# Square root and a VectorE reciprocal in the norms, and attention denominators inverted on VectorE, in a graph network kernel

## The chip, the cores and the metric

The kernel runs on one core of a Trainium2 chip. A core has TensorE (matmuls; PE in the profile, PEld its weight loads), VectorE (DVE), ScalarE (ACT), GpSimd (POOL) and SyncE (SP), which run side by side and wait for each other on semaphores. The metric is the device time of one launch in microseconds, as a median of several runs. The kernel before takes 5458.76 us (three runs, 5454.02 to 5467.08).

## The reference, cut to what matters

```python
h = relu(_layernorm(x)); x = x + gat(h)        # two attention layers, 4 heads
h = relu(_layernorm(x)); x = x + lanczos(h)    # three products with the weighted adjacency
h = relu(_layernorm(x)); x = x + sage(h)       # three aggregations, each with its own layer norm
h = relu(_layernorm(x)); x = x + edge_conv(h)  # gather, relu, scatter, then a layer norm

def _layernorm(x, eps=1e-05):
    return (x - mean) / sqrt(var + eps)        # over the 128 features of a node
# attention: alpha = w / max(denom[dst], 1e-16), w = exp(e - max)
# sage: prelu(layer_norm(h @ Ws + mean_of_neighbours @ Wn + b))
```

There are 3125 nodes with 128 features and 100,000 edges.

## The kernel before, in words

The features lie on the 128 partitions and the nodes along the free axis, padded to NP = 3136 columns. Element-wise work is cut into 7 chunks of 448 columns (`chunk`, CH = 7, CW = 448), the attention into 4 quarters of 784 columns (`wide`, AQ = 4). The order on each engine is written out by hand; nothing is scheduled by a planner, and an engine takes its instructions in that order. A mean over features is a matmul with a matrix of 1/128, so mean and variance stand in PSUM (`big[:, b, :]`, chunk b in bank b), already spread over all partitions.

Stages in order of time: norm 0, while SyncE clears the edge matrices in HBM; building the edge matrices (POOL scatters, 784 of them); masks and maxima; attention of layer 0; turning the weights; attention of layer 1; norm 1 and three aggregations with the weights (matmuls over 25 row tiles, `aggregate`); norm 2 and three sage layers, each an aggregation and its own norm; norm 6 and the 120 rounds of messages; norm 7 and the output.

`layer_norm(k)` stands once for each engine. TensorE makes means, VectorE subtracts them (L1496), ScalarE squares (L1197), TensorE makes variances. ScalarE then takes the logarithm of all seven chunks out of PSUM (L1202), waits for the last, and takes exp(-0.5 x) of each (L1205). VectorE multiplies a chunk as soon as its exponential is done (L1502; in norm 7 `stretched`, L2085, and the addition to X, L2093). A sage layer does the same with `centre`, `square`, `log` (L1413) and `scale` (L1416) on ScalarE, and on VectorE `scaled` (L1979), `bent` (L1984) and `result` (L1992 to L1998), with ScalarE's `negative` (L1420) between `scaled` and `bent`.

In an attention quarter VectorE works through 25 row tiles with two `logits` (L1738) and two `weigh` (L1745) each; `copy_sums` takes the sums out of PSUM, SyncE places them in P2 (numerators) and P3 (denominators), and `bound(q)` (L1722) raises the denominators to 1e-16, for quarters 0 to 2 inside the next quarter (at its row tile 22), for quarter 3 after the last. Then ScalarE takes the logarithm of all of P3 (L1366) and exp(-x) chunk by chunk (L1368), VectorE multiplies (L1773), ScalarE adds the bias and clips (L1371, semaphore `attended`). Layer 1's first product waits for all seven chunks of that.

After norms 1 and 2 and the first two sage layers an aggregation follows. Its first row tile takes the chunks one by one as they come (`part_ready`), and its second row tile starts behind the seventh chunk.

## Time and profile before

| | |
|---|---|
| median of 3 runs | 5458.76 us |
| the profiled execution, and its span | 5464.72 us, 5463.0 us |
| TensorE busy | 3347.2 us, 61% |
| VectorE busy | 4046.6 us, 74% |
| ScalarE busy | 1883.2 us, 34% |
| GpSimd busy | 3917.0 us, 72% |
| mean granted TensorE clock | 0.789 of full speed |

No engine is busy for the whole span, since the stages have different limits. The time by slices of 136.6 us shows this:

```profile
PE   1323222222222566777533477769999999899998
DVE  5799988889884998999699899982612110677776
ACT  1000000000002446999544499980001110433334
POOL 0388888888888888999888789983056650477786
```

Each digit is a share of busy time in tenths. The attention quarters are slices 15 to 19 and 22 to 26, the aggregations 27 to 33, the rounds of messages 34 to 39.

### The profile page before, as it was taken

The numbers are of one execution on the slowest core, as the hardware profiler recorded it, in microseconds if no ns is written. First come the engines' busy times: TensorE is split into PE (matmuls) and PEld (weight loads), VectorE is DVE, ScalarE is ACT, GpSimd is POOL, SyncE is SP. The second block draws the span as 40 slices with busy tenths as digits, with TensorE's granted clock in tenths as the row PEclk, the third lists the DMA queues.
The fourth block names the chain that finished last, engine by engine and source line by source line (L and its number), as shares of the span: only waits on it lengthen the run. The fifth ranks groups of instructions, "written<-read, shape, count | busy, mean of one in ns | idle before, by whom it ended". The sixth has DMA issues, their size and how long they took to land.

```text
span 5463.0 us, 73672 instructions
## 1 busy us (share of the span) xinstructions
PE 3347.2 (61%) x22715; PEld 2079.5 (38%) x22716; DVE 4046.6 (74%) x6653; ACT 1883.2 (34%) x2463; POOL 3917.0 (72%) x2523
## 2 busy tenths in 40 slices
PE   1323222222222566777533477769999999899998
PEld 1322222222221222222333222225444445699997
DVE  5799988889884998999699899982612110677776
ACT  1000000000002446999544499980001110433334
POOL 0388888888888888999888789983056650477786
PEclk6555555555556878999755799999999999999999
DMA  9622222222226983343599534348775677344454
GB/s 408 216 1 1 1 1 1 1 1 1 1 1 190 352 321 99 102 109 93 153 318 316 179 102 109 93 101 283 255 266 193 223 239 258 110 145 148 145 146 110
DMA packets 507288, 790.25 MB, mean 145 GB/s; under 512 B 294189, under 2 KB 389788, under 8 KB 469400
## 3 DMA queue, kind: packets, MB, share of 16 engines
q1 hardware_dynamic: 336886, 750.71, 41.6%
q0 software_dynamic: 164128, 35.36, 9.2%
q10 hardware_dynamic: 6146, 2.68, 0.2%
q8 instruction: 55, 0.90, 0.1%
q14 instruction: 73, 0.60, 0.0%
HBM read 603.67 MB, written 165.59 MB: 141 GB/s over the span
## 4 chain that ended last, share of the span: by engine, by line
POOL 26%; PE 20%; DVE 18%; issue 17%; DMA 8%; ACT 3%; SPq 1%; DVEq 0%; POOLq 0%; ACTq 0%
PE PS L753 18%; POOL edge_weight_and_count L682 17%; POOL feature_major L741 10%; DVE tiles L1745 7%; DVE feature_major L1685 5%; DVE tiles L1738 4%; DMA tiles<-edge_weight_and_count 4%; DMA copies_then_records<-edge_count 3%; PE PS L930 1%; ACT copies_then_records L1292 1%; DVE smax L1697 0%; DMA edge_weight_turned<-copies_then_records 0%; PE PS L1113 0%; DMA edge_weight_turned<-turned_tail 0%; SPq L499 0%
## 5 line engine op out<-in xcount | busy, mean ns | idle before, releaser
L703 POOL DMA_INDIRECT sorted_edges<-record_slot,place_slot x784 | 1629.2, 2078 | 277.0 <-issue 230.3
L682 POOL DMA_INDIRECT edge_weight_and_count<-weight_and_count,target x784 | 1234.4, 1574 | 448.0 <-issue 245.6
L741 POOL DMA_INDIRECT feature_major<-message_table,copies_then_records x480 | 580.4, 1209 | 370.5 <-DMA message_table<-node_major 224.4
L797 PE MATMUL PS<-consts,key_slot 128*128 128x128 f32 x798 | 198.2, 427 | 1026.0 <-DVE target L1560 1022.4
L753 PE MATMUL PS<-tiles,node_major 128*128 128x448 f32 (+1 forms) x2100 | 817.5, 547 | 10.4 <-ACT node_major L1218 10.4
L753 PE MATMUL PS<-tiles 128*64 128x392 f32 (+1 forms) x3200 | 630.2, 515 | 282.8 <-DVE tiles L1745 280.0
L1745 DVE SCALAR_TENSOR_TENSOR tiles<-tiles,copies_then_records 128x1568 f32<-128x1568 f32 (+1 forms) x400 | 698.6, 1781 | 13.2 <-ACT tiles L1323 12.5
L1685 DVE SCALAR_TENSOR_TENSOR feature_major<-tiles,s,feature_major 128x1600 f32<-128x1600 f32 (+3 forms) x384 | 679.4, 1848 | 35.7 <-ACT tiles L1279 35.5
L722 POOL DMA_INDIRECT paired_edges<-copies_then_records,edges x328 | 327.3, 998 | 391.8 <-issue 349.1
L797 PEld LDWEIGHTS PS<-consts,key_slot 128*128 128x128 f32 x798 | 155.0, 223 | 1048.1 <-DVE target L1560 1044.3
L753 PEld LDWEIGHTS PS<-tiles,node_major 128*128 128x128 f32 (+1 forms) x2100 | 399.7, 193 | 387.9 <-issue 372.2
L1537 DVE TENSOR_SCALAR_CACHE_REDUCE feature_major<-PS,key_slot 128x1792 bf16<-128x1792 f32 (+1 forms) x406 | 464.1, 1214 | 0.0
L1537 DVE TENSOR_SCALAR_CACHE_REDUCE tiles<-PS,key_slot 128x1792 bf16<-128x1792 f32 (+1 forms) x392 | 448.1, 1213 | 0.0
L753 PEld LDWEIGHTS PS<-tiles 128*64 128x64 f32 (+1 forms) x3200 | 199.4, 138 | 584.3 <-DVE tiles L1745 400.7
L1738 DVE SCALAR_TENSOR_TENSOR tiles<-feature_major,s 128x784 f32<-128x784 f32 (+1 forms) x400 | 394.2, 1025 | 21.5 <-DMA feature_major<-logit_row_parts 21.5
L1113 PE MATMUL PS<-tiles,feature_major 128*128 128x128 f32 x2880 | 390.8, 279 | 17.7 <-ACT feature_major L1457 17.1
L1323 ACT ACTIVATE tiles<-PS,s 128x784 f32<-128x784 f32 (+1 forms) x400 | 361.7, 906 | 59.2 <-PE PS L999 55.6
L1329 ACT ACTIVATE tiles<-tiles,s 128x784 f32<-128x784 f32 (+1 forms) x400 | 374.8, 937 | 0.0
L1316 ACT ACTIVATE PS<-feature_major,s 128x784 f32<-128x784 f32 (+1 forms) x400 | 362.8, 907 | 24.5 <-DMA feature_major<-logit_row_parts 24.5
L1113 PEld LDWEIGHTS PS<-tiles,feature_major 128*128 128x128 f32 x2880 | 352.4, 193 | 20.0 <-issue 19.9
L1129 PE MATMUL PS<-node_major,tiles 128*128 x1920 | 350.9, 303 | 0.0
L753 PE MATMUL PS<-copies_then_records,consts 128*128 128x512 f32 (+3 forms) x350 | 205.4, 743 | 228.2 <-ACT copies_then_records L1285 228.2
(362 smaller groups left out, 4996.2 us busy)
## 6 DMA issues: line engine op xcount, KB each, us to landing
tiles<-edge_weight_turned SPq DMA_DIRECT2D x72, 1568.0 KB, 8.2
tiles<-edge_count SPq DMA_DIRECT2D x72, 1568.0 KB, 8.2
tiles<-edge_weight_and_count SPq DMA_DIRECT2D x48, 1600.0 KB
edge_weight_and_count<-feature_major SPq DMA_DIRECT2D x48, 1568.0 KB, 39.4
copies_then_records<-edge_count SPq DMA_DIRECT2D x192, 392.0 KB
tiles<-edge_weight_and_count SPq DMA_DIRECT2D x48, 1536.0 KB, 8.9
feature_major<-types_and_sources SPq DMA_DIRECT2D x120, 512.0 KB, 4.4
edge_weight_turned<-copies_then_records SPq DMA_DIRECT2D x48, 768.0 KB, 4.8
```

Source lines behind the costliest of these rows:

```text
L682: nc.gpsimd.indirect_dma_start(out=edge_d, out_offset=bass.IndirectOffsetOnAxis(ap=idx[:, s, a:a + 1], axis=0), in_=pay[:, s, a, :], in_of ...
L703: nc.gpsimd.indirect_dma_start(out=rec_d, out_offset=bass.IndirectOffsetOnAxis(ap=place_slot[:, s, a:a + 1], axis=0), in_=rec_slot[:, s, a ...
L741: nc.gpsimd.indirect_dma_start(out=msg[i % GATHERED][:, a, :], out_offset=None, in_=table_d, in_offset=bass.IndirectOffsetOnAxis(ap=rec[:, ...
L753: return nc.tensor.matmul(out_ap, lhsT, rhs, start=start, stop=stop)
L1113: last = nc.tensor.matmul(flat[:, bass.ds(to, TP)], messages[:, c, :], hot[u][:, first + c, :], start=False, stop=False, skip_group_check= ...
L1316: A_(kinks[h][0:n], two(rows[0:n, m % 2, 0, h, :]), ACT.Relu, bias=by_source(s8, t, h), scale=0.8).then_inc(S("kink_made"), 1)
L1323: A_(two(U[c % 3][0:n, h, :]), kinks[h][0:n], ACT.Exp, bias=by_source(s2, t, h)).then_inc(S("exp_e"), 1)
L1329: A_(U[c % 3][0:n, h, :], U[c % 3][0:n, h, :], ACT.Exp, bias=by_source(s2, t, h)).then_inc(S("exp_made"), 1)
L1537: v.tensor_scalar(e.columns(s, b, b, e.g).rearrange("p (a n) -> p a n", n=TP), turned_keys[s][:, b:e.g, :], ks[:, s, b:b + 1], None, ALU.i ...
L1685: v.scalar_tensor_tensor(part, mask[u][0:n, :], sc, part, ALU.subtract, ALU.min).then_inc(S("seg_step"), 1)
L1738: v.scalar_tensor_tensor(U[c % 3][0:n, h, :], rows[0:n, q % 2, 0, h, :], sc, rows[0:n, q % 2, 1, h, :], ALU.add, ALU.max).then_inc(S("u_ma ...
L1745: v.scalar_tensor_tensor(part, part, 1.0, B[c % 2][0:n, :].unsqueeze(1).to_broadcast([n, 2, AW]), ALU.min, ALU.mult).then_inc(S("w_made"), 1)
```

## The change

Every norm takes one square root (of variance + eps) from PSUM on ScalarE in place of logarithm and exponential, and VectorE inverts it in place with `reciprocal`, one chunk ahead of the multiplication (two ahead in a sage layer and in norm 7). In a sage layer `negative` moves into ScalarE's loop over chunks, and the loading of the logarithm's table at its head goes. In the attention, `bound(q)` inverts its quarter on VectorE right after raising it; logarithm and exponential on ScalarE go. In the tail, the first five chunks are multiplied ahead of `bound(3)`, and layer 1's first product takes chunks as they come.

```diff
 # TensorE
-                    product([(W, P1)], [("attended", CH)], "gat_h")
+                    product([(W, P1)], [], "gat_h", ("attended", 0))
...
-                        pe.wait_ge(S("sage_log"), CH * j + b + 1)
+                        pe.wait_ge(S("sage_scale"), CH * j + b + 1)
 # ScalarE, layer_norm
-                    o.add(A_(chunk(LN[k][2], b), big[:, b, :], ACT.Ln, bias=col("eps5")))
-                o.done()
-                for b in range(CH):
-                    A_(chunk(LN[k][2], b), chunk(LN[k][2], b), ACT.Exp, scale=-0.5).then_inc(S("ln_scale"), 1)
+                    A_(chunk(LN[k][2], b), big[:, b, :], ACT.Sqrt, bias=col("eps5")).then_inc(S("ln_scale"), 1)
 # ScalarE, attention
-                act.wait_ge(S("sums_bounded"), AQ * (layer + 1))
-                o(A_(P3, P3, ACT.Ln))
-                for q in range(CH):
-                    A_(chunk(P3, q), chunk(P3, q), ACT.Exp, scale=-1.0).then_inc(S("att_inverse"), 1)
 # ScalarE, sage
+                def root(b):
                     act.wait_ge(S("sage_var"), CH * j + b + 1)
-                    A_(chunk(P3, b), big[:, b, :], ACT.Ln, bias=col("eps5")).then_inc(S("sage_log"), 1)
+                    A_(chunk(P3, b), big[:, b, :], ACT.Sqrt, bias=col("eps5")).then_inc(S("sage_scale"), 1)
...
-                nc.scalar.preload_act_table_set("natural_log")
                 for b in range(CH):
                     centre(b)
                     if b >= 1:
                         square(b - 1)
                     if b >= 3:
-                        log(b - 3)
+                        root(b - 3)
+                    if b >= 5:
+                        negative(b - 5)
 # VectorE, layer_norm
+            def inverse_root(k, b):
+                dve.wait_ge(S("ln_scale"), CH * LN_AT[k] + b + 1)
+                v.reciprocal(chunk(LN[k][2], b), chunk(LN[k][2], b)).then_inc(S("ln_inverse"), 1)
...
+                inverse_root(k, 0)
                 for b in range(CH):
-                    dve.wait_ge(S("ln_scale"), at + b + 1)
+                    if b + 1 < CH:
+                        inverse_root(k, b + 1)
+                    dve.wait_ge(S("ln_inverse"), at + b + 1)
 # VectorE, attention
-                    v.tensor_scalar(p3, p3, 1e-16, None, ALU.max).then_inc(S("sums_bounded"), 1)
+                    o(v.tensor_scalar(p3, p3, 1e-16, None, ALU.max))
+                    o(v.reciprocal(p3, p3))
...
-                bound(AQ - 1)
                 for q in range(CH):
-                    dve.wait_ge(S("att_inverse"), CH * layer + q + 1)
+                    if q == 3 * AW // CW:
+                        bound(AQ - 1)
                     v.tensor_tensor(chunk(P1, q), chunk(P2, q), chunk(P3, q), ALU.mult).then_inc(S("att_scaled"), 1)
 # VectorE, sage (norm 7 likewise, with inverse_root)
+                inverted(0)
+                inverted(1)
                 scaled(0)
                 for b in range(CH):
+                    if b + 2 < CH:
+                        inverted(b + 2)
                     if b + 1 < CH:
                         scaled(b + 1)
                     bent(b)
```

The three pieces below show where instructions move. First VectorE from the end of layer 1's attention into norm 1; `copy_sums` is the COPY, `bound` the TENSOR_SCALAR. Before:

```order
L1729 COPY feature_major<-PS 128x784
L1722 TENSOR_SCALAR feature_major<-feature_major 128x784
L1773 TENSOR_TENSOR feature_major<-feature_major 128x448 x7
L1518 TENSOR_TENSOR feature_major<-feature_major 128x448 x7
L1496 TENSOR_TENSOR feature_major<-feature_major,PS 128x448 x7
L1502 SCALAR_TENSOR_TENSOR feature_major<-feature_major 128x448 x7
```

Five multiplications now stand ahead of `bound(3)`, and seven reciprocals stand between the multiplications of norm 1, as here, in the same place of the changed kernel:

```order
L1726 COPY feature_major<-PS 128x784
L1770 TENSOR_TENSOR feature_major<-feature_major 128x448 x5
L1718 TENSOR_SCALAR feature_major<-feature_major 128x784
L1719 RECIPROCAL feature_major<-feature_major 128x784
L1770 TENSOR_TENSOR feature_major<-feature_major 128x448 x2
L1514 TENSOR_TENSOR feature_major<-feature_major 128x448 x7
L1489 TENSOR_TENSOR feature_major<-feature_major,PS 128x448 x7
L1481 RECIPROCAL feature_major<-feature_major 128x448 x2
L1498 SCALAR_TENSOR_TENSOR feature_major<-feature_major 128x448
L1481 RECIPROCAL feature_major<-feature_major 128x448
L1498 SCALAR_TENSOR_TENSOR feature_major<-feature_major 128x448
```

VectorE thus has an instruction of a kind that it did on single columns only. Next ScalarE at the end of the last sage layer, from the last chunk's centring (L1405), before:

```order
L1409 ACTIVATE feature_major<-feature_major 128x448
L1413 ACTIVATE feature_major<-PS,columns 128x448 x3
L1416 ACT_TABLE_LOAD
L1416 ACTIVATE feature_major<-feature_major 128x448 x2
L1420 ACTIVATE feature_major<-feature_major,columns 128x448
L1416 ACTIVATE feature_major<-feature_major 128x448
```

In the changed kernel (L1402 `square`, L1406 `root`, L1410 `negative`) the same place of a sage layer reads:

```order
L1402 ACTIVATE feature_major<-feature_major 128x448
L1406 ACTIVATE feature_major<-PS,columns 128x448
L1410 ACTIVATE feature_major<-feature_major,columns 128x448
L1406 ACTIVATE feature_major<-PS,columns 128x448
L1410 ACTIVATE feature_major<-feature_major,columns 128x448
L1406 ACTIVATE feature_major<-PS,columns 128x448
L1410 ACTIVATE feature_major<-feature_major,columns 128x448 x3
```

The table load and the seven exponentials are gone, and each `negative` stands behind a root. Over the whole program ScalarE's table loads go from 20 to 5; the last of them is the one ahead of norm 1's roots, so from there to the end none stands in the order.

## Rows read from the trace of the kernel before

**Rows 1.** Busy time by window: PE, PEld, DVE, ACT, POOL; clock; DMA share; GB/s.
```profile
213.00:1693.00 1480.00, 384.78 (x8073) 355.13 (x8073) 1287.79 (x2584) 31.73 (x164) 1233.24 (x784) 0.52 0.23 1
2100.00:2636.00 536.00, 392.53 (x1980) 121.96 (x1980) 530.45 (x403) 506.06 (x600) 490.51 (x142) 0.98 0.39 101
3700.00:4325.00 625.00, 601.27 (x1675) 304.68 (x1674) 172.22 (x389) 44.19 (x79) 268.25 (x271) 0.97 0.73 251
```

**Rows 2.** Waits, in the sage norms: us in total, times, longest.
```profile
DVE feature_major L1979 <- ACT feature_major L1416: 56.6, 3, 18.9
```

**Rows 3.** VectorE groups by shape: out<-in, count, busy us, mean ns, idle before.
```profile
L1914 DVE RECIPROCAL columns<-columns 128x1 f32<-128x1 f32 x3 | 0.5, 164 | 1.0 <-ACT columns L1390 1.0
...
L1554 DVE TENSOR_TENSOR junk_step<-junk_step,border_ahead 128x1 f32<-128x1 f32 x56 | 8.9, 159 | 1.9
L1553 DVE TENSOR_SCALAR border_last<-junk_step 128x1 f32<-128x1 f32 x56 | 8.6, 154 | 1.9
L1535 DVE COPY border_key<-key_slot 128x1 f32<-128x1 f32 x57 | 8.5, 149 | 0.0
...
L1502 DVE SCALAR_TENSOR_TENSOR feature_major<-feature_major 128x448 f32<-128x448 f32 x28 | 15.3, 619 | 32.0 <-ACT feature_major L1205 32.0
...
L1900 DVE TENSOR_SCALAR feature_major<-feature_major,columns 128x448 f32<-128x448 f32 x7 | 3.0, 444 | 0.0
```

**Rows 4.** Timeline (start, us, engine, line), ScalarE and VectorE behind norm 0.
```profile
39.66 0.33 ACTq L1236 DMA_DIRECT2D consts<-in_L_gnn_W_dram  x1
...
147.72 3.16 ACT L1248 ACTIVATE feature_major<-PS 128x448 f32<-128x448 f32 x7 [104.70 <-issue]
...
161.75 0.26 DVE L1655 COPY s<-PS 128x96 f32<-128x96 f32 x1 [44.69 <-PE PS L753]
```

**Rows 5.** Timeline, tail of layer 0's attention.
```profile
2647.30 0.57 DVE L1722 TENSOR_SCALAR feature_major<-feature_major 128x784 f32<-128x784 f32 x1 [8.30 <-DMA feature_major<-feature_major]
...
2659.36 7.80 PE L753 MATMUL PS<-feature_major,consts 128*128 128x448 f32 x14 [19.77 <-ACT feature_major L1371]
...
2667.20 0.54 ACT L1248 ACTIVATE feature_major<-PS 128x448 f32<-128x448 f32 x1 [0.21 <-PE PS L753]
```

**Rows 6.** Timeline, tail of layer 1's attention, VectorE.
```profile
3650.93 0.57 DVE L1722 TENSOR_SCALAR feature_major<-feature_major 128x784 f32<-128x784 f32 x1 [8.21 <-DMA feature_major<-feature_major]
...
3662.98 3.85 DVE L1518 TENSOR_TENSOR feature_major<-feature_major 128x448 f32<-128x448 f32 x7 [2.87 <-ACT feature_major L1371]
```

**Rows 7.** Timeline, norm 1 and the aggregation behind it.
```profile
3674.80 3.79 ACT L1202 ACTIVATE feature_major<-PS,columns 128x448 f32<-128x448 f32 x7
...
3680.51 3.84 DVE L1502 SCALAR_TENSOR_TENSOR feature_major<-feature_major 128x448 f32<-128x448 f32 x7 [8.74 <-ACT feature_major L1205]
...
3683.81 12.84 PE L753 MATMUL PS<-tiles,node_major 128*128 128x448 f32 x28 [0.91 <-ACT node_major L1218]
```

**Rows 8.** Timeline, norm 2 and the aggregation behind it.
```profile
4157.08 1.28 ACT L1202 ACT_TABLE_LOAD   x1
4158.38 3.99 ACT L1202 ACTIVATE feature_major<-PS,columns 128x448 f32<-128x448 f32 x7
...
4167.59 13.29 PE L753 MATMUL PS<-tiles,node_major 128*128 128x448 f32 x28 [1.21 <-ACT node_major L1218]
```

**Rows 9.** Timeline, norm of the first sage layer.
```profile
4312.41 0.62 ACT L1413 ACTIVATE feature_major<-PS,columns 128x448 f32<-128x448 f32 x1
...
4335.46 1.26 DVE L1992 SCALAR_TENSOR_TENSOR feature_major<-feature_major,columns,PS 128x448 f32<-128x448 f32 x2
...
4335.00 13.22 PE L753 MATMUL PS<-tiles,node_major 128*128 128x448 f32 x28 [4.23 <-ACT node_major L1218]
```

**Rows 10.** Timeline, norm 6 (first two rows) and norm 7.
```profile
4677.11 1.28 ACT L1202 ACT_TABLE_LOAD   x1
...
4684.11 3.84 DVE L1502 SCALAR_TENSOR_TENSOR feature_major<-feature_major 128x448 f32<-128x448 f32 x7 [7.63 <-ACT feature_major L1205]
...
5441.74 1.28 ACT L1202 ACT_TABLE_LOAD   x1
...
5455.60 1.15 DVE L2093 TENSOR_TENSOR feature_major<-feature_major 128x448 f32<-128x448 f32 x2
```

More of the change, by code:

```diff
@@ L1409, in square @@
                     A_(chunk(P3, b), chunk(P2, b), ACT.Square).then_inc(S("sage_square"), 1)
-                def log(b):
+                def root(b):
                     act.wait_ge(S("sage_var"), CH * j + b + 1)
-                    A_(chunk(P3, b), big[:, b, :], ACT.Ln, bias=col("eps5")).then_inc(S("sage_log"), 1)
-                def scale(b):
-                    A_(chunk(P3, b), chunk(P3, b), ACT.Exp, scale=-0.5).then_inc(S("sage_scale"), 1)
+                    A_(chunk(P3, b), big[:, b, :], ACT.Sqrt, bias=col("eps5")).then_inc(S("sage_scale"), 1)
                 def negative(b):
@@ L1427, in _ @@
                     if b >= 3:
-                        log(b - 3)
+                        root(b - 3)
+                    if b >= 5:
+                        negative(b - 5)
                 square(CH - 1)
                 for b in range(CH - 3, CH):
-                    log(b)
-                act.wait_ge(S("sage_log"), CH * (j + 1))
-                for b in range(CH):
-                    scale(b)
-                    if b >= 1:
-                        negative(b - 1)
+                    root(b)
+                    negative(b - 2)
+                negative(CH - 2)
                 negative(CH - 1)
@@ L1975, in _, with inverted @@
                     v.tensor_tensor(chunk(P0, b), big[:, b, :], chunk(Dinv, b), ALU.mult).then_inc(S("sage_agg"), 1)
+                def inverted(b):
+                    dve.wait_ge(S("sage_scale"), CH * j + b + 1)
+                    v.reciprocal(chunk(P3, b), chunk(P3, b)).then_inc(S("sage_inverse"), 1)
                 def scaled(b):
-                    dve.wait_ge(S("sage_scale"), CH * j + b + 1)
+                    dve.wait_ge(S("sage_inverse"), CH * j + b + 1)
                     v.scalar_tensor_tensor(chunk(P2, b), chunk(P2, b), col(f"g{j + 1}"), chunk(P3, b),
@@ L2083, in stretched @@
             def stretched(b):
-                dve.wait_ge(S("ln_scale"), CH * LN_AT[7] + b + 1)
+                dve.wait_ge(S("ln_inverse"), CH * LN_AT[7] + b + 1)
                 v.scalar_tensor_tensor(chunk(P2, b), chunk(P2, b), col("lng"), chunk(P3, b),
                                        ALU.mult, ALU.mult).then_inc(S("out_scaled"), 1)
+            inverse_root(7, 0)
+            inverse_root(7, 1)
             stretched(0)
             for b in range(CH):
+                if b + 2 < CH:
+                    inverse_root(7, b + 2)
                 if b + 1 < CH:
```

## The prediction, made before the changed kernel ran

> **What bounds the kernel now.** I read three views in this order. The busy times by window say which engine sets a stage. While the edge matrices are built, GpSimd has 784 scatters with 1233 us of work and gaps of issue between them in 1480 us; in an attention quarter VectorE is busy 530.45 of 536 us, so whatever is added to it there lengthens the run; in the aggregations TensorE is busy 601 of 625 us [rows 1]. The waits show what stands between stages: in the three sage norms VectorE waits 56.6 us for ScalarE's exponentials, all told [rows 2]. The timeline of each norm shows that nothing else runs there, so that its length is added to the run; what the change touches is thus the short, serial stretches between the long stages, and VectorE inside the attention. The one exception is norm 0. Behind it ScalarE issues its parameter loads from 39.66 us on and copies the first product only at 147.72 us, after 104.70 us of issuing; VectorE meanwhile does other work and then waits 44.69 us, until 161.75 us [rows 4]. Norm 0 can become 40 us longer on VectorE and nothing is late.
>
> **The price on which all hangs** is that of a reciprocal over 448 and over 784 columns. The trace has it on one column only, with 164 ns. An addition of two tensors takes 159 ns on one column, an operation with a constant 154 ns, a copy 149 ns [rows 3]. The engine's usual rate is about one column a cycle: 619 ns for 448 columns against 159 ns for one give (619 - 159)/447 = 1.03 ns a column [rows 3]. From below: if the reciprocal streams at that rate, 448 columns take 0.62 us, or 0.44 us if it streams like the operation with a constant in the last of these rows. From above: the one column of the reciprocal costs 5 ns more than the addition's and 10 ns more than that of the operation with a constant. If that is no start-up but the work on the column, each column pays it: 1.03 + 5 = 6.0 ns or 1.03 + 10 = 11.0 ns a column, so 2.9 or 5.1 us for 448. (Measured from the copy it would be 16 ns; but a copy does no arithmetic, and the reciprocal does.) The two rows with arithmetic are equally near, so I take their middle, 8.5 ns a column: 0.164 + 447 x 0.0085 = 3.96 us for 448 columns and 0.164 + 783 x 0.0085 = 6.82 us for 784. That I believe in per-column work at all rests on this: the start of every arithmetic operation in these rows is alike within 5 ns, and the one that divides is outside, on the expensive side. The Trainium skill has a rule that speaks against this change: "VectorE: DVE Perf Modes", "First, the fixed hardware budget", says that the reciprocal is an iterated division with a repeat count of 8. By that rule and the page's 0.96 GHz a column would take an estimated 8.3 ns and the sum below would be 148 us in place of 153; a streaming program would give a gain instead. The one-column row agrees with the rule as far as one column can.
>
> Neighbouring VectorE operations overlap by 0.08 us (seven of 0.62 us take 3.84, so 0.54 each), and I count 3.88 us for a reciprocal in a series, 0.54 for a multiplication, 0.60 for an operation with a column operand (1.26 us for two) [rows 3, 7, 9]. A square root takes what the logarithm in its place takes, 0.62 us [rows 9].
>
> **Norms 1, 2, 6, 7.** Removed on the path are a table load, seven exponentials and the wait for the last logarithm; added are seven reciprocals on VectorE, which now is the only engine at work: 7 x 3.88 + 7 x 0.54 = 30.9 us from the first root to the last product.
> - Norm 1: first root done at 3674.80 + 0.62 = 3675.4, last product at 3706.4. The next row tile of the aggregation waits for it: its first seven matmuls ended at 3683.81 + 12.84/4 = 3687.0, now at 3706.4 + 0.5 = 3706.9. That is +19.9 us [rows 7].
> - Norm 2: the root's table is already loaded, so the 1.28 us in front go: first root done at 4157.08 + 0.62 = 4157.7, seventh matmul at 4189.1 against 4167.59 + 13.29/4 = 4170.9. +18.2 [rows 8].
> - Norm 6: likewise 4677.11 + 0.62 + 30.9 = 4708.6, against 4684.11 + 3.84 = 4687.95. All of the message stage starts behind it. +20.7 [rows 10].
> - Norm 7: 5441.74 + 0.62 + 27.2 + 7 x 0.60 + 7 x 0.54 = 5477.5, against 5455.60 + 1.15 = 5456.75, the end of the run. +20.8 [rows 10].
>
> Together +79.6 us. Of the table loads the row shows 1.28 us and the activation starting 0.02 us behind [rows 8]. The Trainium skill, "ScalarE: Activation LUTs", "What ACT_TABLE_LOAD costs", has a drain of 1.38 us beside the load for each switch; by that three norms would lose 4 us less. The row shows no such drain here, and the row decides.
>
> **Sage layers.** Here VectorE can start earlier, since roots leave ScalarE while later chunks are still centred: the first is done at 4312.41 + 0.62 = 4313.0. VectorE has 7 x 3.88 + 21 x 0.60 = 39.8 us of work from there, ending at 4352.8, against 4335.46 + 1.26 = 4336.7 before: +16.1 for the third layer, behind which norm 6 waits. For the first two the seventh matmul of the next aggregation comes at 4353.3 against 4335.00 + 13.22/4 = 4338.3, +15.0 each. Sum +46.1 [rows 9]. The wait that moves into ScalarE's loop (`negative(b)` behind `scaled(b)`) holds up the centring of the last chunk and the last roots behind it. With the reciprocals that slow, VectorE has two reciprocals queued ahead and takes each root later than ScalarE delivers it, so this costs nothing; TensorE's variances behind it have the same cover.
>
> **Attention.** Six reciprocals of 784 columns (three in each layer) stand in a stretch in which VectorE never rests: 6 x (6.74 + 0.04 for the ordered wait) = +40.7 us [rows 1]. In the tails the seven multiplications lose their wait for ScalarE, five go ahead while the sums are placed, and one reciprocal of 6.82 us follows the bound. Layer 0: bound done at 2647.87, inverse at 2654.7, last multiplication 2655.9, clipped 2656.5, product 1.1 us a chunk (7.80/7) for two chunks and its copy at about 2659.2, against 2667.20 + 0.54: -8.5 us [rows 5]. Layer 1: 3651.50, 3658.4, 3659.5, clipped 3660.2, against 3662.98: -2.8 us [rows 6]. Norm 0: reciprocals hidden as shown; ScalarE's loads are issued behind the roots and not behind the exponentials, so the chain to 161.75 starts some 2 us earlier: -2 [rows 4].
>
> **Sum.** 79.6 + 46.1 + 40.7 - 8.5 - 2.8 - 2 = +153 us on the profiled execution's 5464.7, so 5618. That execution was 6 us above the median of the runs shown, and against the median I forecast 5612 us, 2.8% slower. Each ns a column is worth 49 x 0.447 + 8 x 0.783 = 28.2 us (49 chunks and 8 quarters on the path). At 6.0 ns the median would be 5541, at 11.0 ns 5682. The change breaks even at 8.5 - 153/28.2 = 3.1 ns a column.
>
> **Rivals.**
> 1. The reciprocal streams at one column a cycle, and the 5 or 10 ns are start-up. Then all else that the change does is a gain: no table loads, seven roots for fourteen activations, early multiplications. From the sum: 153 - 49 x (3.96 - 0.62) - 8 x (6.82 - 0.97) = -57 us, or 5402 us (5399 if it streams at 444 ns for 448, since then ScalarE's roots set the pace). It decides below 3.1 ns a column. For it: 5 ns is little to rest on. Against it: the row is out on the expensive side of all three others. Chance 0.14.
> 2. The reciprocal is slow but the attention hides its six: 153 - 40.7 = +112, 5571 us. For it stands that the chain there passes now and then through block loads; against it 530.45 busy of 536, which leaves 5.5 us in all. Chance 0.05.
> 3. The reciprocal is as slow as measured from the copy, 16 ns a column: 7.5 x 28.2 = 212 us more, 5824 us. Chance 0.02.
>
> **Chances and range.** The forecast, with 6 to 11 ns a column, has 0.79. About 0.2% is what a measurement tells from no change. Faster 0.14, same 0.01, slower 0.85. The range of 5530 to 5690 us holds the two ends of the forecast and rival 2, and leaves out rivals 1 and 3 and a little of the forecast.
>
> **What would show it.** The groups of VectorE must show 56 reciprocals of 448 columns with 2.9 to 5.1 us each, and 8 of 784 with 4.9 to 8.8 us. The waits of VectorE for the exponentials must be gone, and TensorE must wait for VectorE's last product in each norm. In the attention, row tile 22 of a quarter must be 6.8 us longer than its neighbours. VectorE must still wait for TensorE at the first attention columns, some 20 us less than 44.69. A mean near 0.6 us would prove the forecast wrong in sign; a mean right and a time 40 us below it would speak for rival 2.

## The result and the profile after

The changed kernel takes 5560.48 us (median of 4 runs, 5555.22 to 5567.03) against 5462.92 us (median of 4, 5454.02 to 5469.03) for the kernel before on the same chip. The ratio on record is 1.0170, 95% interval 1.0156 to 1.0185; the quotient of the two medians is 1.0179, a little more. So the change costs 98 us by the medians and 93 us by the ratio. It is slower, as forecast, where the prediction said 153 us, and inside the range. The profiled execution took 5555.22 us with a span of 5553.5 us, 90.5 us more than the profiled one of before; a second pair of executions (e9 and e10 below) has 93.4 us.

The first thing to look at is the operation that the trace of before did not show. These are VectorE's groups by shape in the changed kernel: line, engine, operation, out<-in, count, busy us, mean ns, idle time before.

```profile
L1481 DVE RECIPROCAL feature_major<-feature_major 128x448 f32<-128x448 f32 x35 | 102.3, 2934 | 10.2 <-ACT feature_major L1202 10.2
...
L1976 DVE RECIPROCAL feature_major<-feature_major 128x448 f32<-128x448 f32 x21 | 61.5, 2940 | 24.0 <-ACT feature_major L1406 24.0
...
L1719 DVE RECIPROCAL feature_major<-feature_major 128x784 f32<-128x784 f32 x8 | 40.4, 5053 | 0.3
```

A reciprocal is slow and its cost goes by the column: (5053 - 2940)/(784 - 448) = 6.29 ns a column, where the prediction took 8.5 and had 6.0 and 11.0 as bounds [rows 3]. Sixty-four of them are 204.2 us of new work on VectorE.

The busy times by window, over the same lengths as [rows 1], say that GpSimd's scatters did not change and that in the attention VectorE is busy as before (528 of 536 us). The third window can't be compared with its row of before: norm 1 ends 39 us later here, so the window still holds most of its reciprocals.

```profile
210.00:1690.00 1480.00, 384.05 (x8059) 354.30 (x8057) 1287.18 (x2580) 31.73 (x164) 1232.51 (x784) 0.52 0.23 1
2097.00:2633.00 536.00, 389.19 (x1932) 120.34 (x1932) 528.22 (x395) 494.02 (x587) 489.31 (x152) 0.96 0.39 100
3700.00:4325.00 625.00, 582.73 (x1608) 294.28 (x1608) 222.54 (x444) 27.43 (x52) 235.83 (x236) 0.95 0.71 246
```

Norm 6 in the timeline (start, us, engine and line), to be laid beside [rows 10]:

```profile
4748.16 4.67 ACT L1202 ACTIVATE feature_major<-PS,columns 128x448 f32<-128x448 f32 x7
...
4748.81 5.76 DVE L1481 RECIPROCAL feature_major<-feature_major 128x448 f32<-128x448 f32 x2 [1.17 <-ACT feature_major L1202]
...
4754.49 0.56 DVE L1498 SCALAR_TENSOR_TENSOR feature_major<-feature_major 128x448 f32<-128x448 f32 x1
4754.97 2.94 DVE L1481 RECIPROCAL feature_major<-feature_major 128x448 f32<-128x448 f32 x1
...
4771.16 1.09 DVE L1498 SCALAR_TENSOR_TENSOR feature_major<-feature_major 128x448 f32<-128x448 f32 x2
...
4772.36 2.93 PE L753 MATMUL PS<-consts,feature_major 128*128 128x128 f32 x12 [20.20 <-DVEq L1468]
```

ScalarE is done with all seven roots 4.67 us after the first began. VectorE needs 23.4 us from the start of its first reciprocal to the end of its last product, 3.33 us a chunk, and TensorE stands for 20.20 us waiting for it, where it waited 8.57 us before. The table load in front (4677.11 in [rows 10]) is gone, as the prediction had it, and so is the wait for the exponentials. (In the traces the table loads go from 24 to 5, not from 20.)

In the sage norms the wait of [rows 2] (56.6 us for the exponentials) is 24.0 us for the roots (the group of L1976 above). The engine that waits is now ScalarE:

```profile
4363.73 0.67 ACT L1410 ACTIVATE feature_major<-feature_major,columns 128x448 f32<-128x448 f32 x1 [1.82 <-DVE feature_major L1980]
4364.30 0.61 ACT L1398 ACTIVATE feature_major<-PS,columns 128x448 f32<-128x448 f32 x1
...
4384.76 0.67 ACT L1410 ACTIVATE feature_major<-feature_major,columns 128x448 f32<-128x448 f32 x1 [3.89 <-DVE feature_major L1980]
...
4387.75 2.61 PE L753 MATMUL PS<-tiles,node_major 128*128 128x448 f32 x3 [9.39 <-ACT node_major L1215]
4388.21 1.26 DVE L1993 SCALAR_TENSOR_TENSOR feature_major<-feature_major,columns,PS 128x448 f32<-128x448 f32 x2
```

`negative` (L1410) holds up the centring of the last chunk (L1398 at 4364.30), but VectorE runs without a gap from 4357.42 to 4389.47, so it costs nothing, as predicted.

In the attention something more is lost behind the reciprocal. This is the timeline of one inner quarter's row tile 22:

```profile
2356.34 5.05 DVE L1719 RECIPROCAL feature_major<-feature_major 128x784 f32<-128x784 f32 x1
...
2361.43 1.82 DVE L1742 SCALAR_TENSOR_TENSOR tiles<-tiles,copies_then_records 128x1568 f32<-128x1568 f32 x1
...
2363.40 2.88 PE L753 MATMUL PS<-tiles 128*64 128x392 f32 x8 [5.66 <-DVE tiles L1742]
...
2366.94 0.91 ACT L1320 ACTIVATE tiles<-PS,s 64x784 f32<-64x784 f32 x1 [7.37 <-PE PS L999]
...
2367.88 1.78 DVE L1742 SCALAR_TENSOR_TENSOR tiles<-tiles,copies_then_records 64x1568 f32<-64x1568 f32 x1 [1.04 <-ACT tiles L1320]
```

and these are the busy times by window (columns as above; the number behind POOL's is TensorE's granted clock), before and behind the stall:

```profile
2345.00:2356.00 11.00, 7.88 (x42) 2.51 (x44) 11.00 (x10) 10.55 (x13) 10.69 (x3) 1.00 0.33 83
...
2362.00:2366.00 4.00, 2.60 (x8) 1.03 (x9) 4.00 (x4) 0.00 (x0) 3.39 (x3) 0.50 0.01 1
```

While VectorE divides, TensorE has nothing to do for 5.66 us. Behind that it is granted 0.50, its lower level of 1.2 GHz, in place of 2.4 GHz; its eight matmuls, 1.54 us a little earlier, take 2.88 us; ScalarE gets its row late, and VectorE waits 1.04 us more. An inner quarter costs 6.2 us and not 5.05. The prediction did not have that.

VectorE's waits for ScalarE's rows (us in total, times, longest) over one whole attention stage, layer 1's, show how regular this is, first before:

```profile
DVE tiles L1745 <- ACT tiles L1323: 6.5, 5, 1.8
```

and after:

```profile
DVE tiles L1742 <- ACT tiles L1320: 9.0, 8, 1.8
```

There are three more waits, and in each layer three of them are 1.03 or 1.04 us long and stand just behind the three reciprocals. With the ordered wait between raising and inverting, 0.08 us a quarter, they are the 1.1 us beside each reciprocal. That TensorE's lower clock makes the row late is argued from the order of the rows above; no run holds the clock up.

The tail of layer 0, beside [rows 5]:

```profile
2654.98 2.76 DVE L1770 TENSOR_TENSOR feature_major<-feature_major 128x448 f32<-128x448 f32 x5
...
2663.22 0.57 DVE L1718 TENSOR_SCALAR feature_major<-feature_major 128x784 f32<-128x784 f32 x1 [5.48 <-DMA feature_major<-feature_major]
...
2663.82 5.05 DVE L1719 RECIPROCAL feature_major<-feature_major 128x784 f32<-128x784 f32 x1
...
2670.29 3.35 PE L753 MATMUL PS<-feature_major,consts 128*128 128x448 f32 x4 [7.42 <-ACT feature_major L1364]
...
2673.68 0.54 ACT L1245 ACTIVATE feature_major<-PS 128x448 f32<-128x448 f32 x1 [0.29 <-PE PS L753]
```

Five multiplications go ahead during the wait for the placed sums, and only two chunks of the product are left behind the reciprocal. From the end of the bound to the end of the last copy it is 10.4 us in place of 19.9.

The stages, read off the timelines as the distance between the same instructions of each kernel (us). Norm 1 runs from the first addition to X, norm 2 from its first square, norm 6 from the end of sage 3, norm 7 from the last scaled message sum to the end of the span; a tail from the copy of the last sums to the last copy of the product (layer 0) or to the first addition to X (layer 1):

```
                before       after      predicted  measured     e1     e5     e6     e7    e11
                (twice)      (twice)    change     change
attention 0     541.0 540.8  560.4 559.2   +20.3    +19.4,+18.4 542.9  559.3  543.0  542.3  542.5
tail 0           29.7  29.9   20.1  20.2    -8.5     -9.6, -9.7  15.9   20.2   17.1   17.0   17.1
attention 1     541.3 541.1  559.3 559.3   +20.3    +18.0,+18.2 544.3  560.4  543.9  544.0  542.5
tail 1           21.2  21.5   16.8  17.1    -2.8     -4.4, -4.4  12.7   16.8   13.5   13.5   13.7
norm 1           21.4  21.6   36.1  35.7   +19.9    +14.8,+14.1  19.9   16.1   17.4   20.4   20.2
norm 2           16.3  16.3   29.5  29.5   +18.2    +13.2,+13.2  13.9   11.2   11.2   14.3   16.3
sage 1           36.7  36.7   45.1  45.3   +15.0     +8.4, +8.6  33.9   32.3   32.3   34.4   36.7
sage 2           36.8  36.8   46.8  46.8   +15.0    +10.1,+10.0  34.8   33.3   33.3   34.0   36.8
sage 3           36.8  36.8   45.2  45.2   +16.1     +8.3, +8.3  32.9   30.7   30.7   31.7   36.8
norm 6           15.2  15.2   28.3  28.3   +20.7    +13.1,+13.2  12.5    8.7    8.7   13.4   15.2
norm 7           25.6  25.4   38.7  38.7   +20.8    +13.1,+13.3  23.0   18.9   18.9   22.1   25.7
```

Two of the columns don't end at the same place. The measured norms 1 and 2 and sage layers end with VectorE's last product or result; the prediction counts norms 1 and 2 and sage 1 and 2 to a matmul of the aggregation behind them. Its own times, taken to the last product or result, give +22.1 and +20.5 for norms 1 and 2 and +16.1 for each sage layer.

The aggregation behind norm 1 shows what lies between the two ends (TensorE in the changed kernel, beside [rows 7]):

```profile
3711.24 5.83 PE L753 MATMUL PS<-tiles,node_major 128*128 128x448 f32 x8 [0.69 <-ACT node_major L1215]
3719.38 1.86 PE L753 MATMUL PS<-tiles,node_major 128*128 128x448 f32 x2 [2.31 <-DVE feature_major L1498]
```

A chunk has two matmuls here, so a row tile has fourteen and not seven. Most of the first row tile is done while VectorE still inverts: it ends 2.9 us behind the last product (at 3726.07), where before it ended 7.0 us behind (at 3691.39). So the slower norm gives back 4.2 us in the stage behind it. e2, e4 and e8, which have the slow norms, show the same 2.9 us behind both norms, e3 and e11, with the norms of before, 6.9 to 8.0 us.

### The profile page after: what moved, and what is told of

Read it like the earlier page. It is cut to its first block, busy times and chain, and to the rows that moved or that the text cites. A ratio compares the mean times of both kernels' runs of the same rounds, so it can differ in the third digit from the quotient of the medians.

```text
span 5553.5 us, 73645 instructions
## 1 busy us (share of the span) xinstructions
PE 3373.4 (61%) x22715; PEld 2087.9 (38%) x22716; DVE 4244.9 (76%) x6717; ACT 1820.2 (33%) x2372; POOL 3910.4 (70%) x2523
## 4 chain that ended last, share of the span: by engine, by line
PE 25%; POOL 22%; DVE 21%; issue 16%; DMA 8%; ACT 2%; SPq 1%; DVEq 0%; POOLq 0%; ACTq 0%
PE PS L753 17%; POOL edge_weight_and_count L682 16%; DVE tiles L1742 7%; POOL feature_major L741 6%; DVE feature_major L1681 5%; DMA tiles<-edge_weight_and_count 4%; DVE tiles L1735 4%; DMA copies_then_records<-edge_count 3%; PE PS L1113 3%; PE PS L1129 2%; DVE feature_major L1481 1%; PE PS L930 1%; DVE feature_major L1976 1%; PE PS L1108 1%; DVE feature_major L1719 1%
## 5 line engine op out<-in xcount | busy, mean ns | idle before, releaser
L741 POOL DMA_INDIRECT feature_major<-message_table,copies_then_records x480 | 571.2, 1190 | 401.7 <-DMA message_table<-node_major 255.5
L753 PE MATMUL PS<-tiles 128*64 128x392 f32 (+1 forms) x3200 | 641.4, 523 | 305.8 <-DVE tiles L1742 304.1
L2057 DVE TENSOR_SCALAR tiles<-lane_row,edges 128x128 f32<-128x128 f32 x1440 | 294.6, 293 | 67.3 <-PE PS L1113 66.9
```

The costliest lines, as they stand in the source:

```text
L741: nc.gpsimd.indirect_dma_start(out=msg[i % GATHERED][:, a, :], out_offset=None, in_=table_d, in_offset=bass.IndirectOffsetOnAxis(ap=rec[:, ...
L753: return nc.tensor.matmul(out_ap, lhsT, rhs, start=start, stop=stop)
```

## The experiments

All times are compared with runs of the kernel before on the same chip, by the ratio on record; differences in us are that ratio times 5463 us, unless they are of stages. The chips differ: the kernel before has a median of 5469.60 us beside e1 to e4, 5466.73 beside e5 to e7, 5478.72 beside e8 and 5464.87 beside e9 to e11.

**e1_cheap_in_place: is it the instruction or its place?** The kernel leaves out the inversion, so its results are not the reference's.

```
- v.reciprocal(chunk(LN[k][2], b), chunk(LN[k][2], b))
+ v.scalar_tensor_tensor(chunk(LN[k][2], b), chunk(LN[k][2], b), 0.1, chunk(LN[k][2], b), ALU.min, ALU.min)
  (the same in the sage layers and, with 0.001, in the attention)
```

> Each of the 64 wide reciprocals becomes one ordinary instruction on the same tile in the same place (scalar_tensor_tensor that limits the value to a constant), so the results are not the reference's; every wait, and what ScalarE does, stays as in the changed kernel. Theory A, the loss is the reciprocals' own time on VectorE: rows of this shape of instruction have 0.68 us at 448 columns where the reciprocal has 2.94, so sage gives back 21 x 2.25 = 47 us; the norms 1, 2, 6 and 7 give back only until TensorE's 1.83 us a chunk bounds them, about 11 each = 45; six inner quarters 6 x 3.9 = 24 and the two tails 8. 5560 - 124 = about 5436 us, 5420 to 5450, which is below the kernel before. Rival B, the loss is the added steps from engine to engine and their order, whatever the instruction costs: stays above 5520. Rival C, the prediction's first rival (one column a cycle would make the change a gain): its -57 us, 5402 to 5410.

Measured: 5419.72 us, ratio 0.9899 (0.9882 to 0.9916), 55 us below the kernel before (50 by the medians). The row that stands where the reciprocals stood:

```profile
L1481 DVE SCALAR_TENSOR_TENSOR feature_major<-feature_major 128x448 f32<-128x448 f32 x35 | 21.3, 617 | 10.4 <-ACT feature_major L1202 10.2
```

With the same waits, the same order and the same ScalarE, an instruction of 0.62 us turns a loss of 93 us into a gain of 55. Theory B, that the new steps between engines cost the time, is dead. The prediction's first rival priced this case at -57 us. The total is close, but its working is not borne out by the stages: those of the table sum to 35.5 us below before, since the sage layers give 8.8 us where the rival's prices would give 22 (there VectorE waits 33.3 us for ScalarE's roots). e1's profiled execution, the slowest of its four, is 38 us shorter than that of before, so the traces can't say where the rest lies. My own figure (-27) was low in the norms because I let TensorE bound a norm at 1.83 us a chunk; norm 6 here takes 12.5 us in all.

**e2_norms_only and e3_attention_only: the two halves of the change.** e2 has the changed norms and sage layers and the attention of before, e3 the reverse.

```
e2: + bound(AQ - 1) before the loop, the reciprocal in it gone, Ln and Exp on ScalarE at the tail, the product waits for all chunks
e3: + layer_norm and sage with Ln and Exp, as before; attention as changed
```

> The norms and the sage stages as in the changed kernel, the attention as before (its tail's logarithm and exponential on ScalarE, none of the quarters' reciprocals). Theory A, the parts add up as the milestones of the two traces do: norm 0 -3.7, norms 1, 2, 6 and 7 and sage about +66, so +62, 5525 us (5515 to 5535). Rival B, the stages are coupled (the later ones made up or lost time that the attention caused): outside 5510 to 5540.

> The attention as in the changed kernel (a reciprocal a quarter on VectorE, the product and the multiplications of the tail by chunks), norms and sage as before. Theory A: milestones have attention 0 +19.4, its tail -9.6, attention 1 +18.0, its tail -4.4 and the small matmuls between +1.8 to +2.6; together +25 to +28, 5490 us (5482 to 5497). Rival B, the prediction's second rival (the six inner reciprocals are hidden in the sweep, and the milestones' +18 is something else that the norm before it brought): only the tails are left, -14, 5450 us.

Measured: e2 5540.71 us, ratio 1.0128 (1.0111 to 1.0145), +70 us; e3 5492.06 us, ratio 1.0041 (1.0029 to 1.0052), +22 us. Together +1.69%, and the whole change has +1.70%: the halves add up. e2 is above what I had (+62; its 5540.71 us as it stands would be rival B's by 0.7 us, but the chip is 7 us slower, and the ratio gives 5533 us, inside theory A's range), e3 somewhat below. In e3 both attention stages take 559.4 and 559.7 us, with nothing else changed around them: the six inner reciprocals are not hidden, and the prediction's second rival is dead.

**e4_inner_cheap: the price of an inner quarter.** It leaves the inner quarters' inversion out.

```
- o(v.reciprocal(p3, p3))
+ o(v.reciprocal(p3, p3) if q == AQ - 1 else v.scalar_tensor_tensor(p3, p3, 0.001, p3, ALU.min, ALU.min))
```

> The changed kernel with only the six inner quarters' reciprocals of the attention made an ordinary instruction of 784 columns (some 1.1 us for 5.05; results differ from the reference). Theory A, each inner quarter costs its own time and nothing more: 6 x 3.95 = 24 us back, 5537 us. Theory A2, the stall has a tail: TensorE goes slower behind it (the traces have 19.4 and 18.0 us for 3 x 5.05 = 15.2, so 3 to 4 us more in each attention): 24 + 7, 5529 us. Rival B, hidden in the sweep: within 5 us of 5560.

Measured: 5537.18 us, ratio 1.0115 (1.0098 to 1.0132), 30 us less than the changed kernel's ratio gives. That the time itself is theory A's 5537 is the chip's doing; the ratio gives 5526 us, and the stages decide. Both attention stages take 544.7 us in place of 559.3 to 560.4. An ordinary instruction of 0.98 us costs the stage (544.7 - 541.0)/3 = 1.2 us, a reciprocal of 5.05 us costs 6.2: the reciprocal and 1.1 us beside it (theory A2). VectorE waits for ScalarE's rows five times in a stage here, as before the change, and never behind the cheap instruction. The hidden case (rival B) is out again.

**e8_halved: what the extra 1.1 us is.** Two reciprocals of 392 columns, one source tile apart.

```
+ def invert(q, half):
+     p3 = wide(P3, q)[:, half * AH:(half + 1) * AH]
+     o(v.reciprocal(p3, p3))
+ at t == 22: bound(q - 1); invert(q - 1, 0)      at t == 23: invert(q - 1, 1)
+ in the tail: bound(AQ - 1); invert(AQ - 1, 0); invert(AQ - 1, 1)
```

> As the changed kernel, but each quarter's reciprocal of 784 columns in the attention is two of 392, and in the sweep the second half comes one source tile later than the first (at the tail one behind the other). In the changed kernel an inner quarter costs the stage 18.5 / 3 = 6.2 us for a reciprocal of 5.05; behind it TensorE, idle for 5.66 us, shows a granted clock of 0.50 and takes 2.88 us for eight matmuls instead of 1.54, and VectorE then waits 1.04 us for ScalarE. Theory A, the 1.1 us beyond the reciprocal is that clock's fall after the long pause: with pauses half as long the clock stays at 1.00 and each inner quarter costs only 2 x 2.6 = 5.2 us: an attention stage of 556.5 to 557.5 us instead of 559.3 to 560.4, the total 5 to 6 us under the changed kernel (ratio to before 1.016 instead of 1.017, not to be told from the medians, only from the stage). Rival B, the extra is the refilling of a pipeline at each stall, whatever its length: it comes twice, and the stage takes 562 to 564 us. Rival C, short stalls are partly absorbed by what lies ready: under 555 us.

Measured: 5581.84 us, ratio 1.0182 (1.0160 to 1.0204); the attention stages take 560.0 and 557.8 us. The timeline of the halved stall:

```profile
2357.51 2.60 DVE L1722 RECIPROCAL feature_major<-feature_major 128x392 f32<-128x392 f32 x1
...
2362.08 2.88 PE L753 MATMUL PS<-tiles 128*64 128x392 f32 x8 [3.17 <-DVE tiles L1745]
...
2365.46 2.58 DVE L1722 RECIPROCAL feature_major<-feature_major 128x392 f32<-128x392 f32 x1
```

and the busy times by window, TensorE's granted clock behind POOL's:

```profile
2356.00:2360.00 4.00, 1.86 (x10) 0.70 (x10) 3.97 (x3) 4.00 (x6) 3.39 (x3) 1.00 0.20 53
...
2362.00:2365.00 3.00, 2.92 (x9) 1.21 (x10) 3.00 (x3) 0.00 (x0) 2.02 (x2) 0.50 0.00 0
```

My theory A fell: behind a pause of 3.17 us, too, the clock is 0.50 and the eight matmuls take 2.88 us. What the shorter stall avoids is VectorE's wait of 1.04 us behind it: the waits for ScalarE's rows are five in a stage again. So a stretch at the lower clock need not cost anything by itself. Against the saving, two halves cost 2 x 2.60 = 5.20 us in place of 5.05, and once in each stage `copy_sums`, which now comes right behind the second half, waits 1.2 to 1.4 us. The mean of the two stages is 558.9 us where unhalved ones have 559.2 to 560.4, under a microsecond for three quarters, and the whole run does not show it. Rival B (562 to 564) and rival C (under 555) are out as well. That the fall of the clock follows the pause is shown by the rows; that it, and not the pause itself, makes VectorE's wait in the changed kernel is not.

**e5_inverse_root: one operation on ScalarE in place of root and reciprocal.**

```
- A_(chunk(LN[k][2], b), big[:, b, :], ACT.Sqrt, bias=col("eps5"))
+ A_(chunk(LN[k][2], b), big[:, b, :], ACT.Abs_reciprocal_sqrt, bias=col("eps5"))
  (the same in the sage layers; inverse_root and inverted are gone)
```

> As the changed kernel, but in the norms and in sage ScalarE takes the inverse square root itself from PSUM (one activation, abs_reciprocal_sqrt with epsilon as its bias, in place of the square root), so the 56 reciprocals of the norms on VectorE are gone; attention as in the changed kernel. Theory A, the reciprocals' own time: at each norm TensorE's 1.83 us a chunk is what remains, with 1.2 us behind its last chunk: 24.1 becomes about 12.3, 4 x 12 = 47 us; sage is then ScalarE's, five activations of about 2.5 us a chunk, 17.6 us where VectorE had 32: 3 x 14.4 = 43 us. 5560 - 90 = 5470 us (5458 to 5482), no change from the kernel before within its +22 of the attention. Rival B, an inverse square root is dearer on ScalarE than a square root (0.63 us at 448 columns): each 0.1 us more a chunk costs 2.1 us in sage, and at three times the time it would stay above 5500.

Measured: 5452.21 us, ratio 0.9974 (0.9964 to 0.9984). ScalarE's group:

```profile
L1202 ACT ACTIVATE feature_major<-PS,columns 128x448 f32<-128x448 f32 x35 | 19.2, 640 | 0.4
```

The inverse root takes 0.64 us, what the root takes, so rival B is out. I expected 90 us less than the changed kernel and got 107, which is outside my range. The sage layers gave 40.8 us (expected 43), the four norms 77.7 (expected 47): again my 1.83 us a chunk was wrong. ScalarE paces a norm, with 0.54 us a chunk (seven inverse roots take 3.76 us in norm 6), and TensorE's variances keep ahead of it.

**e6_inverse_root_quarters, e7_logarithm_by_chunk and e11_quarters_on_scalar: other ways to the same result.** All three take the quarter's denominators to ScalarE:

```
+ nc.scalar.preload_act_table_set("natural_log_exp_and_others")      # once before each sweep
+ def quarter_inverse(q):
+     act.wait_ge(S("sums_bounded"), AQ * layer + q + 1)
+     o(A_(wide(P3, q), wide(P3, q), ACT.Ln))
+     A_(wide(P3, q), wide(P3, q), ACT.Exp, scale=-1.0).then_inc(S("att_inverse"), 1)
+ at t == 23: quarter_inverse(q - 1); the last one before chunk 5 of the tail
```

All three have the changed tail, in which the product and the multiplications go by chunks. e6 has the norms of e5. e7 has Ln and Exp in the norms, chunk by chunk out of that same table. e11 has the norms of before.

> As e5_inverse_root, and the attention's denominators are inverted a quarter at a time on ScalarE (Ln and Exp from one table that holds both, in the sweep's last steps, loaded once before the sweep); chunked product and multiplications as in the changed kernel. Theory A, ScalarE has room in the sweep (VectorE is busy 530 of 536 us there): the six inner quarters cost VectorE nothing, -31 with the tail of the stall; the last quarter takes 2 us instead of 5, -6. 5470 - 37 = 5433 us (5420 to 5445). Rival B, ScalarE's two activations of 784 columns (about 1.8 us) push the exponentials that VectorE waits for: up to 6 x 1.8 = 11 us of it is lost again, 5444; a table switch at each quarter would show as a 1.28 us row and add 6 x 2.6 = 15.

> As e6_inverse_root_quarters, but norms and sage go by logarithm and exponential as before the change, chunk by chunk out of the table that holds both, without a wait for all chunks and without a second table load. Theory A: a norm is still bounded by TensorE's 1.83 us a chunk (Ln 0.65 and Exp 0.56 fit in), with 0.6 us more at its end: +2.4 over four; sage is ScalarE's with six activations, 3.1 us a chunk: 21.6 against 17.6, +12 over three. 5433 + 15 = 5448 us (5435 to 5460), under the kernel before by some 15. Rival B, the gain over the kernel before comes from the inverse root alone and not from going by chunk without the wait: 5463 or more.

> Norms and sage as before the change. In the attention the tail of the changed kernel (product and multiplications by chunks), with each quarter's denominators inverted on ScalarE by Ln and Exp out of one table that holds both, in the sweep's last steps. Theory A, from the stages of e6: attentions +2.0 and +2.7 us over before, tails -12.7 and -7.8; together -16, 5453 us beside a before of 5469 (ratio 0.997). Rival B, the gain of the tail stands only together with faster norms: 1.000.

Measured: e6 5415.62 us, ratio 0.9910 (0.9894 to 0.9927), the fastest of all that compute the whole reference; e7 5434.84 us, 0.9939 (0.9922 to 0.9955); e11 5447.92 us, 0.9971 (0.9960 to 0.9982). e6 is faster than my range (5420 to 5445) and e7 just under its own (5435 to 5460); e11 is as expected. ScalarE's two groups for a quarter in e6:

```profile
L1339 ACT ACTIVATE feature_major<-feature_major 128x784 f32<-128x784 f32 x8 | 6.9, 857 | 0.3
L1338 ACT ACTIVATE feature_major<-feature_major 128x784 f32<-128x784 f32 x8 | 6.8, 846 | 9.3 <-DVE feature_major L1725 9.3
```

A quarter's inverse costs ScalarE 1.7 us and the attention stage 0.4 to 0.9 us (2.0 and 2.6 us for three in e6, 1.5 and 1.3 in e11), against 6.2 us on VectorE. In e7 a norm is 3 to 5 us longer than in e6 and still shorter than before (13.4 against 15.2 in norm 6): going by chunk out of one table is worth something without any new function. e11 shows that the changed tail together with inverses by quarters on ScalarE is a gain of its own, without faster norms (tails 12.6 and 7.5 us shorter, attention 1.5 and 1.3 us longer); the two were not tried apart. Its rival B is out, and e7's (5463 or more) too.

**e9_before_again and e10_after_again: what repeats.** Both kernels unchanged, one execution each.

> The kernel before once more, for its trace. Between the traces so far the message stage (from the end of norm 6 to the last scaling of its sums) takes 742.5, 742.5, 744.6, 747.9, 749.5, 750.9, 758.8 and 768.8 us, in the order of the mean duration of the 480 indirect gathers (1190 to 1246 ns). Theory A, that spread is of the execution and not of the kernel: the stage comes out away from 749.5 by some us with the gathers' mean (480 x the difference in it), and the stages that VectorE bounds repeat within 0.6 us (attention 540.5 to 541.5, sage 36.7, norm 6 15.2). Rival B, the changed kernel itself shortens the message stage by 7 us: here again 749 to 750.

> The changed kernel once more, for its trace. Theory A as for e9_before_again: the stages that the change touches repeat within 1 us (attention 559 to 561, sage 45.1, 46.8, 45.2, norm 6 28.3), the message stage need not (742.5 before). Summed without it, the loss is +97 to +98 us as in the first pair of traces. Rival B: the message stage is 742 to 743 again.

Measured: 5472.92 and 5566.32 us. The stages of the table repeat within 0.3 us, but for attention 0 (1.2) and norm 1 (0.4) of the changed kernel. The message stage took 753.2 and 745.8 us (first 749.5 and 742.5), so each kernel came back within 4 us of itself, but outside the one us that rival B gave it, and the two are 7 us apart both times. The loss summed without this stage is 97.4 us in the first pair and 100.8 in the second, where I had 97 to 98. e9's 3.7 us more are in part its gathers' (1214 for 1209 ns, 2.3 us), as theory A has it. The stage does not go with the norms: e3, with the norms of before, has 742.5, and e4 and e8, with the changed ones, have 758.8 and 768.8. It goes with the gathers on GpSimd, here of the changed kernel and of e8:

```profile
L741 POOL DMA_INDIRECT feature_major<-message_table,copies_then_records x480 | 571.2, 1190 | 401.7 <-DMA message_table<-node_major 255.5 <-issue 145.6 <-PE PS L1113 0.6
```

```profile
L741 POOL DMA_INDIRECT feature_major<-message_table,copies_then_records x480 | 598.3, 1246 | 402.7 <-DMA message_table<-node_major 256.5 <-issue 145.9 <-PE PS L1113 0.3
```

480 x (1246 - 1190) ns = 27 us for 26.3 us of stage. The gathers don't explain all: the changed kernel's two executions have 1190 and 1191 ns and differ by 3 us. What makes a gather of the same data 1190 ns in one program and 1246 in another is open; no run was made for it.

## Why the prediction was right, and where it was off

**The sign and the mechanism** were right: the reciprocal has a price for every column, nothing hides 49 of the 56 chunks nor any of the eight quarters, and e1 shows that this price alone decides (-55 us without it, +93 with it, both by the ratio). The durations lie at the low end of what the prediction would accept (2.94 us of 2.9 to 5.1, 5.05 of 4.9 to 8.8). The inference from one column held: 5 to 10 ns more than a neighbour on one column was work on the column and no start-up.

**The size** was off by the term that the prediction called the one on which all hangs. It took 8.5 ns a column, the middle of 6.0 and 11.0; the chip has 6.29, near the lower of the two rows, the addition. The choice of the middle rested on two rows 5 ns apart, and nothing in the trace of before could settle it. At the measured durations a chunk costs 3.96 - 2.94 = 1.02 us less than priced and a quarter 6.82 - 5.05 = 1.77. With its own path (49 chunks, 8 quarters) the sum becomes 153 - 50.0 - 14.2 = +89, and the profiled pair has +90.5. The Trainium skill's "VectorE: DVE Perf Modes", "First, the fixed hardware budget", had led to an estimated 8.3 ns; the measurement is 6.29 and decides. That a column costs several times what it costs in an ordinary instruction agrees.

**Term by term**, at the measured durations and to the last product or result: norms 22.1 + 20.5 + 20.7 + 20.8 - 28 x 1.02 = 55.5, measured +54.2; sage layers 3 x 16.1 - 21 x 1.02 = 26.9, measured +26.8; six inner quarters 40.7 - 6 x 1.77 = 30.1, measured +37.4; tails -11.3 - 2 x 1.77 = -14.8, measured -14.0; norm 0 -2, measured -1.9 at the first attention columns and -3.4 where attention 0 starts. What the aggregations give back behind norms 1 and 2 and sage 1 and 2 was in the prediction's sum with -6.7 us (19.9 for 22.1 and so on), and -7.7 was measured. Its way there was wrong: it divided 28 matmuls by four row tiles where they are two. So one term was really missing, the 7 us that the attention loses beside the reciprocals.

**What made the total come out nearly right in spite of it** is chance in part. The terms above sum to +93.3 us. In the message stage the changed kernel is 6.9 us shorter (7.4 in the second pair), and before attention 1 it is 4.1 longer (4.2); with both the sum is the pair's +90.5. The causes of these two were not tried, and the message stage's is open as told.

**Norm 0** was hidden, as predicted: its end moved from 44.08 to 59.01 us and the first scatter came 3.8 us earlier (2.4 in the second pair). VectorE's wait of 44.69 us [rows 4] is 27.83 us, some 17 us less where the prediction had 20. **The drain** of 1.38 us beside a table load that the Trainium skill has ("ScalarE: Activation LUTs", "What ACT_TABLE_LOAD costs") is not to be seen in the other runs either. In e7, which still loads a table in each norm, a load takes 1.283 us; in its norm 6 it starts 0.02 us behind the last square and the first logarithm starts 0.01 us behind it.

## What to carry to other kernels

Before a transcendental is moved from ScalarE to VectorE, ask what the operation costs a column there: here a reciprocal over 448 or 784 columns takes about five times as long as an ordinary instruction (2.94 us for 0.62, 5.05 for 0.98), and a short serial stretch pays all of it. Where the trace has the operation only on a narrow tile, a few nanoseconds above its neighbours are a warning; how large the cost is they say only roughly (here 6.0 to 11.0 ns a column, and 6.29 was measured). The wait for ScalarE was better removed on ScalarE itself: one activation that inverts the root, or both functions out of one table, chunk by chunk (e6 -0.9% and e7 -0.6%, both with the attention's inverses on ScalarE too, against +1.7%).

## What the runs showed of the hardware

- Reciprocals in f32 on VectorE: 0.164, 2.60, 2.94 and 5.05 us for 1, 392, 448 and 784 columns. (5053 - 2598)/392 = 6.26 ns a column (2598 ns is the mean of e8's sixteen halves), which leaves a start of some 0.14 us, near the 0.15 to 0.16 us that other operations take on one column.
- `Abs_reciprocal_sqrt` with a bias, from PSUM, takes the 0.64 us that `Sqrt` takes at 448 columns.
- A pause of TensorE as short as 3.17 us between stretches at a granted clock of 1.00 was followed by one at 0.50 (1.2 GHz), in which eight matmuls took 2.88 us for 1.54 (e8). In the changed kernel the pause was 5.66 us.
- An indirect gather's mean duration on GpSimd differed by 5% between programs that issue the same gathers (1190 ns in the changed kernel, 1246 ns in e8), and the stage is 26 us longer with it.
